# Local attention: where the softmax division is done, and by which engine

## The chip, the cores and the metric

The kernel runs on one core of a Trainium2 chip. The metric is the device time of one execution in microseconds (us). The engines are TensorE (PE; its weight loads are listed as PEld), VectorE (DVE), ScalarE (ACT), GpSimd (POOL) and SyncE (SP), which issues the transfers. Each engine runs its own instructions in order and waits on semaphores.

## The reference, cut to what matters

An input of 8 sequences x 1024 tokens x 256 features goes through a dense attention, then through a feed-forward part that is a small transformer of two layers. Each of its layers has this local attention, with 8 heads of 64, over windows of 128 tokens that see their own and the preceding window:

```python
q = l2norm(q) * qs
k = l2norm(k) * ksc
q, k = rotary_xpos(q, k)
sim = jnp.einsum('bhwid,bhwjd->bhwij', bq, bk)      # 128 x 256 for a head and a window
sim = jnp.where(mask, -jnp.finfo(sim.dtype).max, sim)
attn = jax.nn.softmax(sim, axis=-1)
out = jnp.einsum('bhwij,bhwjd->bhwid', attn, bv)
x = x + o @ wo
h = shift_token(x)      # then layer norm, w1, gelu gate, w2, residual
```

The softmax divides each row of the exponentials by its sum. The division is by a number per query and head, so it may also be applied to the rows of the result `out`.

## The kernel before

All arithmetic of this part is in float32. The program has two stages. The first is the dense attention of the 8 sequences; no line of it is touched. The second walks over 4 pairs of sequences and 8 windows of 128 tokens in each (`windows`, with hardware loops over windows 1 to 6 and over the pairs), so 32 windows. In each window it makes two **turns**, one for each layer, and in a turn both sequences of the pair are worked on, as streams X and Y with their own buffers and their own four PSUM banks (`bk` is 0 for X and 4 for Y; a bank holds 128 x 512 float32). Y runs about half a turn behind X.

The order of the work is written by hand for every engine. On PE it is the string in `half` (line 258): steps with the prefix X or Y, where a Y step before the bar belongs to the preceding turn's layer. The steps are `uT` (transpose the input, L734), `q01`, `q2a`, `q2b` and `q0a`, `q0b` (projection to q, k, v, L743), `t` (transpose q and k, L755), `s0` to `s3` (scores, two heads each, L766), `p` (see below), `woa`, `wob` (output projection, L791), `sh` (token shift, L797), `h` (transpose the normed hidden rows, L802), `w1a`, `w1b` (L811) and `w2` (L718). DVE, ACT and POOL have their `turn` functions, which call `blk` by names:

- DVE: F and U (residual after w2, L1203; evict the transposed input, L1228), A2 (sum of squares L1237, rotary products L1238 and L1242, their sums L1247, k times its inverse norm L1251), B1 (evict k, L1256), B2 to B2c (mask, scale and row maximum of the scores, L1267), **B3** (the division), C1 to C3 (residual and layer norm; C3 writes hl, L1307), D1, D2 (gate, L1323). `ln0` and `ln0_end` (L1185 to L1197) are the layer norm of the next window's input, in layer-1 turns only; `finish` writes the result.
- ACT: A (squares of q and k into the buffer pT, L888), B (evict q, L898), V (evict v), E (the exponentials of the 8 heads with their row sums z, L906), C (evict the transposed probabilities and the attention result), H and D (evict hlT, gelu, L929).
- POOL: A (inverse norms of q and k, a power of -0.5, L1520), C (copy k and v of this window to the place of the preceding one, L1532, L1533), D (power for the layer norm, L1540), ln0.

The probabilities go as follows. E leaves in `big` the undivided exponentials of a head, 128 queries x 256 keys, and their sum in a column of z. In B3 DVE takes, for each pair of heads, the reciprocals of two sums (L1279) and multiplies each head's 128 x 256 by its own (L1282), and raises s_pn. PE's step `p` waits for s_pn pair by pair, transposes the 16 blocks of 128 x 128 (L774) into banks bk to bk+3; ACT evicts each bank to pT (L913); PE multiplies with v (L782, two heads side by side on 64 partitions each), so that the result stands transposed in bank bk: partition = feature of two heads, columns = 4 pairs x 128 queries. ACT evicts it to oT (L916), and `woa` waits for that. Two of those order strings matter here, on PE

```python
            for step in ("Xw2 Ys2 XuT Ys3 Xq01 Yp Xq2a Ywoa Ywob Xt Ysh Xq2b Xs0 Xs1 Xs2 Yh Xs3 Yw1a Yw1b "
                         "Xp | Yw2 Xwoa YuT Xwob Yq0a Xsh Yq0b Yq2a Xh Yq2b Xw1a Yt Xw1b Ys0 Ys1").split():
```

and on DVE, where the first part of a turn runs F U (X), B2b B2c (Y), finish (X, in layer-0 turns), B3 (Y), A2 (X), C1 (Y), B1 (X), C2 (Y) and so on, and the second part B2b B2c B3 (X), D2 (Y), ln0, F U (Y), C1 (X). ACT's order in a turn is E (Y), A (X), C (Y), B V E (X), D (Y), C (X), A (Y), H (X), V (Y), D (X), B (Y).

## Time and profile before

| | us |
|---|---|
| median of 3 runs | 5743.0 (5729.33 to 5743.41) |
| the profiled execution, its own time | 5745.48 |
| its span, first to last instruction | 5743.6 |
| PE, DVE, ACT, POOL busy | 5265.5, 4255.0, 2725.2, 1022.7 |
| mean granted TensorE clock | 0.967 |

The span is the time between the first and the last instruction. The busy time of PE adds records that overlap, with ends that are modelled, so its share isn't a measure of how fully the engine works. The rows further below give a start, a length in us, the engine, the line of the kernel and the tensors (out<-in); the bracket at the end of a row is the idle time of the engine before it and who ended it.

### The profile page before, as it was taken

The numbers are of one execution on the slowest core, as the hardware profiler recorded it, in microseconds if no ns is written. First come the engines' busy times: TensorE is split into PE (matmuls) and PEld (weight loads), VectorE is DVE, ScalarE is ACT, GpSimd is POOL, SyncE is SP. The second block draws the span as 40 slices with busy tenths as digits, with TensorE's granted clock in tenths as the row PEclk, the third lists the DMA queues.
The fourth block names the chain that finished last, engine by engine and source line by source line (L and its number), as shares of the span: only waits on it lengthen the run. The fifth ranks groups of instructions, "written<-read, shape, count | busy, mean of one in ns | idle before, by whom it ended". The sixth has DMA issues, their size and how long they took to land.

```text
span 5743.6 us, 93748 instructions
## 1 busy us (share of the span) xinstructions
PE 5265.5 (92%) x29772; PEld 3081.9 (54%) x29772; DVE 4255.0 (74%) x11183; ACT 2725.2 (47%) x5409; POOL 1022.7 (18%) x1341
## 2 busy tenths in 40 slices
PE   4989898989898988899999999999999999999998
PEld 1232323232323232577777777776777776777776
DVE  5878686878687876677777777777777777777776
ACT  0535353535353545444444444454454454444544
POOL 1010100101010100222222222222222222222221
PEclk7989898999898999999999999999999999999999
DMA  4332322232323130000000000000000000000000
GB/s 106 94 60 34 60 34 60 33 60 33 60 34 67 35 62 16 33 7 9 8 7 26 13 7 9 8 7 26 12 7 10 6 7 27 11 6 10 6 8 6
DMA packets 163936, 161.02 MB, mean 28 GB/s; under 512 B 26100, under 2 KB 155976, under 8 KB 163408
## 3 DMA queue, kind: packets, MB, share of 16 engines
q1 hardware_dynamic: 163536, 156.42, 13.1%
q8 instruction: 162, 2.65, 0.2%
q14 instruction: 238, 1.95, 0.1%
HBM read 111.48 MB, written 44.09 MB: 27 GB/s over the span
## 4 chain that ended last, share of the span: by engine, by line
PE 68%; DVE 19%; issue 6%; DMA 2%; SPq 2%; POOL 1%; ACT 1%; DVEq 0%; POOLq 0%; ACTq 0%
PE psum L811 13%; PE psum L743 9%; PE psum L613 8%; DVE mx L1071 8%; PE psum L583 7%; PE psum L718 6%; PE psum L782 4%; PE psum L791 4%; PE psum L603 4%; PE psum L774 3%; PE psum L766 3%; PE psum L755 2%; DVE big_s L1267 2%; PE psum L552 2%; DMA stack<-parts_d 1%
## 5 line engine op out<-in xcount | busy, mean ns | idle before, releaser
L1071 DVE TENSOR_REDUCE mx<-psum 128x1 f32<-128x512 f32 x2048 | 1323.2, 686 | 338.9 <-PE psum L583 334.6
L865 ACT ACTIVATE pr<-psum 128x1024 f32<-128x1024 f32 x1024 | 1000.2, 1021 | 1061.3 <-PE psum L603 1061.2
L583 PE MATMUL psum<-stack 96*128 96x512 bf16 x2048 | 833.7, 413 | 187.4 <-DVE mx L1071 89.7
L906 ACT ACTIVATE big_s<-big_s,mxl_s 128x256 f32<-128x256 f32 x1024 | 507.5, 496 | 656.1 <-DVE mxl_s L1275 656.1
L811 PE MATMUL psum<-hlT_s,w_sb 128*128 128x128 f32 (+1 forms) x6144 | 786.9, 281 | 24.3 <-DVE hlT_s L1312 21.9
L811 PEld LDWEIGHTS psum<-hlT_s,w_sb 128*128 128x128 f32 (+1 forms) x6144 | 693.0, 180 | 158.2 <-ACT hlT_s L921 55.3
L743 PE MATMUL psum<-wqkv_sb,uT_s 128*128 128x512 f32 x1536 | 748.7, 610 | 1.0 <-DVE uT_s L1228 1.0
L583 PEld LDWEIGHTS psum<-stack 96*128 96x128 bf16 x2048 | 198.8, 97 | 979.4 <-DVE mx L1071 866.4
L603 PE MATMUL psum<-stack 99*128 99x512 bf16 x2048 | 628.3, 390 | 19.8 <-issue 18.3
L613 PE MATMUL psum<-pr,vg 128*32 128x512 f32 x4096 | 549.4, 610 | 0.4 <-ACT pr L865 0.4
L766 PE MATMUL psum<-kT_s,qz_s 128*128 128x256 f32 x2048 | 517.9, 391 | 0.0
L1267 DVE CUSTOM_DVE_ANT_0 big_s<-psum,mask_s,rn_s 128x256 f32<-128x256 f32 x1024 | 437.3, 476 | 11.4 <-PE psum L766 5.9
L766 PEld LDWEIGHTS psum<-kT_s,qz_s 128*128 128x128 f32 x2048 | 368.1, 192 | 112.5 <-ACT qz_s L898 48.8
L1520 POOL TENSOR_TENSOR rn_s<-ss_s,neghalf 128x8 f32<-128x8 f32 x256 | 419.8, 1655 | 19.0
L888 ACT ACTIVATE pT_s<-psum 128x1024 f32<-128x1024 f32 x128 | 131.1, 1024 | 568.2 <-PE psum L743 566.7
L718 PE MATMUL psum<-w_sb,pT_s 128*128 128x256 f32 (+1 forms) x1536 | 390.2, 396 | 6.5 <-issue 4.7
L743 PEld LDWEIGHTS psum<-wqkv_sb,uT_s 128*128 128x128 f32 x1536 | 265.5, 192 | 230.5 <-issue 198.7
L603 PEld LDWEIGHTS psum<-stack 99*128 99x128 bf16 x2048 | 197.1, 100 | 278.5 <-issue 75.7
L1282 DVE TENSOR_SCALAR big_s<-big_s,rz_s 128x256 f32<-128x256 f32 x1024 | 315.5, 351 | 18.3
L718 PEld LDWEIGHTS psum<-w_sb,pT_s 128*128 128x128 f32 (+1 forms) x1536 | 271.0, 189 | 100.8 <-issue 59.1
L1323 DVE SCALAR_TENSOR_TENSOR pT_s<-psum,b_sb,pT_s 128x128 f32<-128x128 f32 (+1 forms) x768 | 209.2, 342 | 123.2 <-ACT pT_s L929 115.3
L929 ACT ACTIVATE pT_s<-psum,b_sb 128x128 f32<-128x128 f32 (+1 forms) x768 | 216.5, 367 | 167.9 <-PE psum L811 167.2
(166 smaller groups left out, 6534.4 us busy)
## 6 DMA issues: line engine op xcount, KB each, us to landing
stack<-parts_d SPq DMA_DIRECT2D x384, 128.0 KB, 6.4
parts_d<-parts SPq DMA_DIRECT2D x64, 384.0 KB, 2.5
hn<-in_x SPq DMA_DIRECT2D x8, 1024.0 KB, 9.2
xr<-in_x SPq DMA_DIRECT2D x8, 1024.0 KB, 5.7
x_d<-xr SPq DMA_DIRECT2D x8, 1024.0 KB, 4.4
tab<-tab_d SPq DMA_DIRECT2D x32, 256.0 KB, 2.6
mask_s<-in_mask SPq DMA_DIRECT2D x64, 128.0 KB, 2.3
out_x<-o_s SPq DMA_DIRECT2D x64, 128.0 KB, 1.7
```

The lines of the kernel that those rows point to most:

```text
L583: pe.matmul(psum[:, 6 + kh, :], stack[0:KS, g % 2, 0, u % 2, h, a * P:(a + 1) * P], stack[0:KS, g % 2, 1, kh, h, :], start=True, stop=True ...
L603: mm = pe.matmul(psum[:, h, :], stack[0:KS + PART, (u // 2) % 2, 1, kc // 4, h, (kc % 4) * P:(kc % 4 + 1) * P], stack[0:KS + PART, (u // 2 ...
L613: mm = pe.matmul(psum[h * VW:(h + 1) * VW, 4 + u % 2, :], vg[:, (u // 2) % 2, kc, h, :], pr[:, e % 2, h, :], start=(kc == 0), stop=(kc == ...
L718: mm = pe.matmul(psum[:, bk, 0:D], hid[0:rows, cc, :], w2_sb[0:rows, l, cc, :], start=(cc == 0), stop=(cc == FC - 1))
L743: mm = pe.matmul(psum[:, bk + m, :], w["uT"][:, l, k * (P + 1):k * (P + 1) + P], wqkv_sb[:, l, k, m * INNER:(m + 1) * INNER], start=(k == ...
L766: mm = pe.matmul(psum[:, bk + h // 2, (h % 2) * 2 * P:(h % 2 + 1) * 2 * P], w["qz"][:, h, :], w["kT"][:, l, h // 2, :], start=True, stop=True)
L811: mm = pe.matmul(psum[0:rows, bk + 1 + m // 4, (m % 4) * P:(m % 4 + 1) * P], w1_sb[:, l, k, col:col + rows], w["hlT"][:, k, :], start=(k = ...
L865: act.activation(pr[:, e % 2, 2 * pair:2 * pair + 2, :], psum[:, 2 * pair:2 * pair + 2, :], ACT.Exp, scale=DH ** -0.5).then_inc(s_exp, 1)
L906: ins = act.activation(w["big"][:, h, :], w["big"][:, h, :], ACT.Exp, bias=w["mx"][:, h:h + 1], accum_out=w["z"][:, h:h + 1])
L1071: dve.tensor_reduce(mx[:, u % 2, m, kh:kh + 1], psum[:, 6 + kh, :], AX.X, ALU.max).then_inc(s_max, 1)
L1267: ins = dve.tensor_tensor_reduce(out=w["big"][:, h, :], in0=psum[:, bk + h // 2, (h % 2) * 2 * P:(h % 2 + 1) * 2 * P], in1=w["mask"][:], s ...
L1520: gp.tensor_tensor(w["rn"][:, half_h], w["ss"][:, half_h], neghalf[:, 0:LH], ALU.pow).then_inc(w["s_rn"], 1)
```

## The change

B3 no longer divides the probabilities: PE transposes them undivided, as soon as the exponentials of a pair are there. DVE takes all 8 reciprocals at once. A new block R on POOL repeats each of them 64 times into a new tile rzx (128 queries x 8 heads x 64). In the middle of `p`, after the second of four groups of products, PE transposes rzx in 4 blocks of 128 x 128 into bank bk+1, whose probabilities ACT has evicted by then: that gives the reciprocals in the layout of the result. ACT copies this bank to oT in place of the result. A new block B4 on DVE multiplies the result in bank bk with it into oT, which `woa` waits for. On DVE, the two sums and the product of A2 become a block A3, and B4 stands between them for Y; for X, B4 stands behind D2 of Y. On POOL, R of Y stands first in a turn and R of X behind C of Y.

```diff
--- before.py
+++ after.py
@@ -180,6 +180,7 @@
                 z=tmp(f"z_s{s}", [P, LH]),
                 rz=tmp(f"rz_s{s}", [P, LH]),
                 o=tmp(f"o_s{s}", [P, D]),
+                rzx=tmp(f"rzx_s{s}", [P, LH, LD]),
             ) | {"bk": 4 * s} for s in range(2)]
 
         psum = ctx.enter_context(nc.psum_tensor("psum", [P, 8, HALF], F32))
@@ -242,7 +243,7 @@
         for s in range(2):
             S[s].update({"s_" + n: sem(f"s{s}_{n}") for n in (
                 "mask_in ln0_ag ln0_rs ln0 uT_ps carry uT qkv sq vev ssum "
-                "rn rope kn qkT_ps qz kT s_ps sm exp rz pn pT_ps pT o_ps oT kvprev "
+                "rn rope kn qkT_ps qz kT s_ps sm exp rz rzx r_ps rsb pT_ps pT o_ps oT kvprev "
                 "wo_ps u1 sh_ps sh ub ln_ag ln_rs hl hl_ps hlT g_ps gelu act w2_ps u2 "
                 "oo out").split()})
         X, Y = S
@@ -769,7 +770,7 @@
                 elif name == "p":
                     for h in range(LH):
                         if h % 2 == 0:
-                            pe.wait_ge(w["s_pn"], n * 4 + (h // 2 + 1))
+                            pe.wait_ge(w["s_exp"], n * 4 + (h // 2 + 1))
                         for kb in range(2):
                             mm = pe.transpose(psum[:, bk + h // 2, (2 * (h % 2) + kb) * P:(2 * (h % 2) + kb + 1) * P],
                                               w["big"][:, h, kb * P:(kb + 1) * P], ident[:])
@@ -782,6 +783,12 @@
                                 mm = pe.matmul(psum[(h % 2) * LD:(h % 2 + 1) * LD, bk, m * P:(m + 1) * P],
                                                w["v"][:, l, kb, h * LD:(h + 1) * LD], w["pT"][:, h, kb, :],
                                                start=(kb == 0), stop=(kb == 1))
+                        if m == 1:
+                            pe.wait_ge(w["s_rzx"], n + 1)
+                            for r in range(LH // 2):
+                                rr = pe.transpose(psum[:, bk + 1, r * P:(r + 1) * P],
+                                                  w["rzx"][:, 2 * r:2 * r + 2].rearrange("p h d -> p (h d)"), ident[:])
+                            rr.then_inc(w["s_r_ps"], 1)
                     mm.then_inc(w["s_o_ps"], 1)
                 elif name in ("woa", "wob"):
                     if name == "woa":
@@ -912,9 +919,9 @@
                         act.wait_ge(w["s_pT_ps"], n * 4 + m + 1)
                         act.activation(w["pT"][:, 2 * m:2 * m + 2], psum[:, bk + m, :]
                                        .rearrange("p (h k n) -> p h k n", h=2, k=2), ACT.Copy).then_inc(w["s_pT"], 1)
-                    act.wait_ge(w["s_o_ps"], n + 1)
-                    act.activation(w["oT"][:].rearrange("p a n -> p (a n)"), psum[:, bk, :], ACT.Copy) \
-                        .then_inc(w["s_oT"], 1)
+                    act.wait_ge(w["s_r_ps"], n + 1)
+                    act.activation(w["oT"][:].rearrange("p a n -> p (a n)"), psum[:, bk + 1, :], ACT.Copy) \
+                        .then_inc(w["s_rsb"], 1)
                 elif name == "H":
                     act.wait_ge(w["s_hl_ps"], n + 1)
                     for k in range(DC):
@@ -1242,6 +1249,8 @@
                         ins = dve.tensor_tensor(rs[:, :, :, lo:lo + hd], qk[:, :, :, hi:hi + hd],
                                                 tab[:, l, 2:4, lo:lo + hd].unsqueeze(2).broadcast_to([P, 2, LH, hd]), ALU.mult)
                     ins.then_inc(w["s_rope"], 1)
+                elif name == "A3":
+                    rot = flat[:, 0:2 * INNER].rearrange("p (a h d) -> p a h d", a=2, d=LD)
                     dve.wait_ge(w["s_rope"], n * 4 + 2)
                     for a in range(2):
                         dve.tensor_tensor(flat[:, a * INNER:(a + 1) * INNER], flat[:, a * INNER:(a + 1) * INNER],
@@ -1274,13 +1283,13 @@
                         dve.wait_ge(w["s_sm"], n * 4 + (a // 2 + 1))
                         dve.tensor_scalar(w["mx"][:, a:a + 4], w["mx"][:, a:a + 4], -1.0, None, ALU.mult).then_inc(w["s_sm"], 1)
                 elif name == "B3":
-                    for m in range(4):
-                        dve.wait_ge(w["s_exp"], n * 4 + m + 1)
-                        dve.reciprocal(w["rz"][:, 2 * m:2 * m + 2], w["z"][:, 2 * m:2 * m + 2]).then_inc(w["s_rz"], 1)
-                        dve.wait_ge(w["s_rz"], n * 4 + m + 1)
-                        for h in (2 * m, 2 * m + 1):
-                            ins = dve.tensor_scalar(w["big"][:, h, :], w["big"][:, h, :], w["rz"][:, h:h + 1], None, ALU.mult)
-                        ins.then_inc(w["s_pn"], 1)
+                    dve.wait_ge(w["s_exp"], n * 4 + 4)
+                    dve.reciprocal(w["rz"][:], w["z"][:]).then_inc(w["s_rz"], 1)
+                elif name == "B4":
+                    oT = w["oT"][:].rearrange("p a n -> p (a n)")
+                    dve.wait_ge(w["s_rsb"], n + 1)
+                    dve.wait_ge(w["s_o_ps"], n + 1)
+                    dve.tensor_tensor(oT, psum[:, bk, :], oT, ALU.mult).then_inc(w["s_oT"], 1)
                 elif name == "C1":
                     dve.wait_ge(w["s_wo_ps"], n + 1)
                     dve.tensor_tensor(w["u"][:], psum[:, bk + 1, 0:D], (w["u0"] if l == 0 else w["u"])[:], ALU.add) \
@@ -1341,6 +1350,9 @@
                     blk("B3", Y, *before)
                 blk("A2", X, l, t, it)
                 if prev:
+                    blk("B4", Y, *before)
+                blk("A3", X, l, t, it)
+                if prev:
                     blk("C1", Y, *before)
                 blk("B1", X, l, t, it)
                 if prev:
@@ -1356,6 +1368,7 @@
                 blk("B3", X, l, t, it)
                 if prev:
                     blk("D2", Y, *before)
+                blk("B4", X, l, t, it)
                 if l == 1 and ahead:
                     for s in range(2):
                         ln0(S[s], s, t_next, it + 1)
@@ -1368,6 +1381,7 @@
                 if l == 1 and ahead:
                     ln0_end(Y, 1, t_next, it + 1)
                 blk("A2", Y, l, t, it)
+                blk("A3", Y, l, t, it)
                 if prev and l == 0:
                     finish(Y, 1, t_before, it - 1)
                 blk("B1", Y, l, t, it)
@@ -1400,7 +1414,7 @@
             for name in ("B2b", "B2c"):
                 blk(name, Y, 1, t, last)
             finish(X, 0, t, last)
-            for name in ("B3", "C1", "C2", "C3", "D1", "D2"):
+            for name in ("B3", "B4", "C1", "C2", "C3", "D1", "D2"):
                 blk(name, Y, 1, t, last)
             finish_layer(Y, 1, last * 2 + 1)
             finish(Y, 1, t, last)
@@ -1521,6 +1535,10 @@
                     gp.wait_ge(w["s_rn"], n * 4 + 3)
                     gp.nop(nofuse=True)
                     gp.tensor_scalar(w["rn"][:, 0:LH], w["rn"][:, 0:LH], 8.0, 1.0, ALU.mult, ALU.mult).then_inc(w["s_rn"], 1)
+                elif name == "R":
+                    gp.wait_ge(w["s_rz"], n + 1)
+                    gp.nop(nofuse=True)
+                    gp.tensor_copy(w["rzx"][:], w["rz"][:].unsqueeze(2).broadcast_to([P, LH, LD])).then_inc(w["s_rzx"], 1)
                 elif name == "C":
 
                     gp.wait_ge(w["s_o_ps"], n + 1)
@@ -1541,10 +1559,13 @@
 
             def turn(l, t, it, prev=True, ahead=True):
                 before = (0, t, it) if l == 1 else (1, NT - 1 if is_window(t, 0) else t - 1, it - 1)
+                if prev:
+                    blk("R", Y, *before)
                 blk("A", X, l, t, it)
                 if prev:
                     blk("D", Y, *before)
                     blk("C", Y, *before)
+                blk("R", X, l, t, it)
                 if l == 1 and ahead:
                     for w in S:
                         ln0(w, it + 1)
@@ -1569,7 +1590,7 @@
                 turn(0, t, it)
                 turn(1, t, it, ahead=not (is_window(t, NT - 1) and isinstance(i, int)))
             windows(gp, window)
-            for name in "DC":
+            for name in "RDC":
                 blk(name, Y, 1, NT - 1, PAIRS * NT - 1)
```

## Rows read from the trace of the kernel before

**Rows 1.** The page, busy us (share of span) xinstructions, whole run

```profile
PE 5265.5 (92%) x29772; PEld 3081.9 (54%) x29772; DVE 4255.0 (74%) x11183; ACT 2725.2 (47%) x5409; POOL 1022.7 (18%) x1341
```

**Rows 2.** The two stages by windows: us, busy us (records) per engine, clock, DMA

```profile
0.00:2300.00 2300.00, 1973.68 (x9548) 659.99 (x9548) 1716.11 (x3311) 1073.45 (x1184) 214.88 (x181) 0.93 0.28 53
...
2300.00:5743.60 3443.60, 3291.86 (x20224) 2421.93 (x20224) 2538.91 (x7872) 1651.76 (x4225) 807.78 (x1161) 0.99 0.04 11
```

**Rows 3.** Instruction groups by shape: out<-in xcount | busy us, mean ns | idle before

```profile
L774 PE MATMUL psum<-ident,big_s 128*128 128x128 f32 x2048 | 270.2, 278 | 11.1 <-DVE big_s L1282 5.3
...
L1282 DVE TENSOR_SCALAR big_s<-big_s,rz_s 128x256 f32<-128x256 f32 x1024 | 315.5, 351 | 18.3
...
L1279 DVE RECIPROCAL rz_s<-z_s 128x2 f32<-128x2 f32 x512 | 81.6, 159 | 0.1
...
L1242 DVE TENSOR_TENSOR big_s<-psum,tab 128x512 f32<-128x512 f32 x256 | 163.5, 680 | 0.0
...
L1532 POOL COPY v_s<-v_s 128x512 f32<-128x512 f32 x112 | 70.3, 628 | 3.4
...
L1482 POOL TENSOR_TENSOR vg<-hn,zt 128x512 f32<-128x512 f32 x32 | 33.8, 1057 | 1396.3 <-PE psum L613 927.6 <-DVE zt L1066 468.7
```

**Rows 4.** The chain of waits, 5108 to 5212 us: start us, us, what

```profile
5139.13 1.75 PE psum L774 x16
...
5191.03 0.62 DVE big_s L1282 x2
```

**Rows 5.** Timeline, Y's attention in a layer-1 turn: start us, us, engine line

```profile
5134.95 0.42 DVE L1228 COPY uT_s<-psum 128x256 f32<-128x256 f32 x1
...
5135.43 0.30 PEld L743 LDWEIGHTS psum<-wqkv_sb,uT_s 128*128 128x128 f32 x2 [0.24 <-DVE uT_s L1228]
...
5138.97 1.91 PE L774 MATMUL psum<-ident,big_s 128*128 128x128 f32 x16
...
5139.33 1.03 ACT L888 ACTIVATE pT_s<-psum 128x1024 f32<-128x1024 f32 x1
...
5140.46 1.22 DVE L1237 TENSOR_REDUCE ss_s<-pT_s 128x16 f32<-128x1024 f32 x1 [0.30 <-ACT pT_s L888]
...
5140.90 2.13 PE L782 MATMUL psum<-pT_s,v_s 128*64 128x128 f32 x32
...
5143.92 1.89 PE L791 MATMUL psum<-wo_sb,oT_s 128*128 128x256 f32 x8
...
5144.04 1.29 DVE L1247 TENSOR_TENSOR big_s<-big_s 128x512 f32<-128x512 f32 x2
...
5146.81 0.69 DVE L1256 COPY kT_s<-psum 128x512 f32<-128x512 f32 x1 [0.41 <-PE psum L755]
```

**Rows 6.** Timeline, X's products to Y's next transposes in a layer-1 turn

```profile
5160.79 1.97 PE L782 MATMUL psum<-pT_s,v_s 128*64 128x128 f32 x32
...
5161.32 0.41 DVE L1185 BATCH_NORM_STATS2 x1n_s<-xs 128x6 f32 x1
...
5164.01 0.42 DVE L1197 TENSOR_TENSOR u_s<-u_s,modF 128x256 f32<-128x256 f32 x1
...
5165.77 0.42 DVE L1203 TENSOR_TENSOR u_s<-psum,u_s 128x256 f32<-128x256 f32 x1 [1.33 <-PE psum L718]
...
5166.63 0.38 PE L734 MATMUL psum<-ident,u_s 128*128 128x128 f32 x2
```

**Rows 7.** Timeline, Y's attention in a layer-0 turn

```profile
5190.98 2.83 PE L774 MATMUL psum<-ident,big_s 128*128 128x128 f32 x16
...
5191.29 1.03 ACT L888 ACTIVATE pT_s<-psum 128x1024 f32<-128x1024 f32 x1
...
5193.02 1.21 DVE L1237 TENSOR_REDUCE ss_s<-pT_s 128x16 f32<-128x1024 f32 x1
...
5196.60 1.89 PE L791 MATMUL psum<-wo_sb,oT_s 128*128 128x256 f32 x8
```

## The prediction

> **What bounds the kernel now.** I read the page's busy shares first [rows 1]: PE is recorded busy for 92% of the span and DVE for 74%. Then the two stages by windows [rows 2]: the first 2300 us are the dense attention, whose instructions the change does not touch; the other 3443.6 us hold all of it, with PE at 3291.86 us (96%), DVE at 2538.91 (74%) and weight loads at 2421.93 (70%), at a granted clock of 0.99. A busy PE proves little, since its records overlap: one transpose is recorded at 278 ns [rows 3], while the chain of waits shows 16 of them passing in 1.75 us [rows 4], 0.109 us each. So I went on to the chain and the timeline of one steady window of tokens, 5108 to 5212 us. The chain runs through PE almost everywhere. It leaves PE in two kinds of place: behind DVE's kT copy at 5146.81 [rows 5], a stretch of layer norm and masking that the change leaves alone, and in the layer-0 turn behind DVE's divisions [rows 4], where the 16 transposes stretch from 1.91 us to 2.83 us [rows 5, 7] because they follow the divisions pair by pair.
>
> The stage has 32 windows of tokens, each of two turns (layer 0, layer 1), and each turn has the step "p" twice, for stream Y early and for stream X late: 128 executions (1024 divisions, 8 each) [rows 3]. I cost the four kinds apart.
>
> **Removed and added, each time.** DVE loses eight divisions at 351 ns and four reciprocals at 159 ns, at most 3.4 us together [rows 3]; it gains one reciprocal (an 8-wide one; I take 0.16) and one 128x512 multiply that reads PSUM, nearest L1242 at 680 ns. DVE is relieved by at most 2.6 us, 333 us in all. PE gains four 128x128 transposes: at 0.109 us each, with 0.02 us taken for the break between weight shapes, 0.46 us. The bounds are 0.44 (four at 0.109) and 1.11 us (four at the recorded 278 ns, if nothing overlapped); I take the first kind since sixteen neighbours of the same form pass at that pace. ACT keeps its count: it copies the spread reciprocals instead of the result, 0.60 us either way. POOL gains one 128x512 copy with a repeated input: between 0.63 (L1532, plain copy) and 1.06 us (L1482, two inputs, one repeated) [rows 3]; I take 0.63. No DMA is added or moved, and SP's queue is as it was. The dense stage: 0.
>
> The rows put a transpose at 0.109 us in a stream. [...]
>
> **Where the new waits fall.** B3 now waits for all eight exponentials; behind it on DVE stands A2 of X, which needs ACT's squares, and ACT makes those after the last exponential anyway: nothing. PE's wait for the spread reciprocals holds two of the four groups of products and q2a; DVE's wait in B4 holds A3 and C1, or ln0 and F; ACT's wait for them ends before its old one did; POOL's wait in R holds A, whose input comes later. Four cases, read from the timeline.
>
> (A) Y in a layer-1 turn [rows 5]. The transposes already ran without a stall. The new p ends about 0.35 us later (part of the 0.46 falls into the wait for ACT's evictions: the products took 2.13 us here and 1.97 elsewhere). But the multiply B4 now stands in DVE's queue behind A2 of X, which cannot begin before ACT's squares (end 5140.36; A2's first row at 5140.46) and whose parts before the adds last until 5144.04. B4 thus runs from 5144.04 to 5144.72. The output projection started at 5143.92; now its weight load can follow B4 by 0.06 us (L1228 ends at 5135.37, the load behind it starts at 5135.43), at 5144.78, and I take 0.1 us more because PE stands and no load is ahead. Behind B4 the adds (A3) slip by its length, yet they end under the projection. The kT copy, and with it the DVE-paced stretch, slips by the same amount: +0.95 us.
>
> (B) X in a layer-1 turn [rows 6]. PE is the path: +0.46. DVE ran the next window's layer norm (ln0) well ahead of F (5165.77), which PE's next transpose (L734, 5166.63) waits for. Now B4 of X stands ahead of ln0, waiting for the products (end 5162.76, new 5163.2). It ends about 5163.95; ln0 with its trip to POOL needs 3.11 us (5161.32 to 5164.43), so F starts at 5167.06 instead of 5166.2 (its old place plus 0.46). That is 0.86 late, of which the first half of the projection covers about half: +0.45 more. Together +0.9 us.
>
> (C) Y in a layer-0 turn [rows 7]. The stall goes: the transposes can run at their pace from 5190.98. The squares end at 5192.32 as before (ACT's order is unchanged), A2 starts 0.1 behind them at 5192.42 instead of 5193.02, B4 3.58 us later as in (A), at 5196.0, and the projection can load at 5196.74, where it ran at 5196.60, again with the 0.1: +0.24 us. So the 0.9 us that the stall cost is handed to B4. What is late next is ACT's squares and the DVE work behind them.
>
> (D) X in a layer-0 turn. As B, but no ln0: B4 fits in DVE's idle time before F. +0.46 us.
>
> The reciprocal copy on POOL is free by this timeline: in (A) ACT is past the last exponential at 5139.33, the copy could be done by 5140.4, and PE asks for it after two groups of products, near 5141.9; in the other cases there is more room. It costs as much as it is late beyond that 1.5 us.
>
> **The sum.** 0.95 + 0.90 + 0.24 + 0.46 = 2.55 us per window, times 32 is 82 us; the first turn and the last lack some of the neighbours, so I take 80. The profiled execution took 5745.5 us, 2.5 above the median of 5743.0: 5825 against it, 5823 against the median.
>
> **Rivals.** (1) The waits at B4 cost nothing of their own (the reordered rope work or the next turn takes them up), and only PE's added work counts: 128 times 0.46 is 59 us: 5802. For it: the stage is PE-paced in three of four cases. Against: in (A) DVE's queue has no gap before 5144.04. Chance 0.24.
>
> (2) DVE is the real bound and PE has room: then the 0.92 us that the stall in (C) costs (2.83 less 1.91) comes back in each of 32 windows, and the transposes slip into PE's gaps: 5743 less 29 is 5714, faster. It decides if B4 of Y does not wait behind A2, or if PE's idle 4% lies beside p. For it: PE's weight loads are busy for only 70% of the stage, less than DVE's 74%. Against it: the chain has PE back to back around (B) and (D). [...] Chance 0.06.
>
> (3) A tie: the stall in (C) comes back in full and the transposes cost their 0.46, with (A) hiding its own: 32 times (0.46 times 2 less 0.92) is 0: 5743. Chance 0.06.
>
> (4) POOL's copy is late: with its repeated input it takes some 2.5 us or queues behind other work, beyond the 1.5 us of room. Then PE stands about 1 us in p for Y in both turns, 64 us on top of rival 1, partly instead of the wait at B4: about 5865. Nothing in the trace shows a copy that slow; L1482 is the slowest of its size. Chance 0.09.
>
> My forecast has 0.55. The range goes from below rival 1 to near rival 4: 5780 to 5855; the lower end is PE's added work at its lower bound (56 us) with half of the stall in (C) regained (15), the upper end is the forecast with one more us in each window (a worse case of the two waits at B4). A measurement of this kernel tells 0.3%, about 17 us, from no change. Faster 0.06, same 0.06, slower 0.88.
>
> **What the changed profile should show.** L1282 gone; four transposes reading rzx, with PE busy up by 512 records; the two p steps for Y without the stretch of 2.83 us; the multiply B4 starting right behind the two L1242-like rows in Y's case; PE or its weight load idle before the projection, released by B4 (none or ACT before); F of Y released later in layer-1 turns; POOL's copy under 1.1 us with no PE wait on rzx. The stage grows by 2.5 us a window, most in the layer-1 turn. I am wrong if PE waits on POOL, if the four transposes take over 0.6 us, or if the period of a window stays at its present length although B4 stands where I put it.

## The result, and the profile after

The changed kernel took 5807.47 us (median of 4 runs, 5807.23 to 5810.63) beside 5741.9 us of the kernel before in the same job: a ratio of 1.012, 95% interval 1.0104 to 1.0136. It is slower by some 65 us, where the forecast was 80. The profiled execution took 5807.49 us with a span of 5805.7, against 5743.6 before, so the two spans differ by 62.1 us. The page's busy line and its line on instruction transfers (their number, MB and share of the DMA engines):

```profile
PE 5348.2 (92%) x30284; PEld 3131.0 (54%) x30284; DVE 4000.3 (69%) x9903; ACT 2728.2 (47%) x5409; POOL 1088.8 (19%) x1469
...
q14 instruction: 159, 1.30, 0.1%
```

PE has the 512 added records, and DVE fell from 74% of the span to 69% [rows 1]: DVE was relieved of 255 us and the kernel is slower. The second stage by windows, as [rows 2]:

```profile
2300.00:5805.70 3505.70, 3374.43 (x20736) 2471.32 (x20736) 2284.19 (x6592) 1653.29 (x4225) 872.65 (x1288) 0.99 0.04 11
```

The granted clock is the same 0.99. The cut at 2300 us is the same for both kernels, so this window holds all of the growth by its making. What the stage alone grew is counted further below, from its first products with v. The groups of instructions by shape (busy us, mean ns | idle ahead of them and what ended it), to be read beside [rows 3]:

```profile
L798 PEld LDWEIGHTS psum<-wo_sb,oT_s 128*128 128x128 f32 x1024 | 179.0, 190 | 88.4 <-DVE oT_s L1292 51.0 <-issue 20.9
...
L1292 DVE TENSOR_TENSOR oT_s<-psum,oT_s 128x512 f32<-128x512 f32 x128 | 88.0, 687 | 144.5 <-PE psum L783 144.5
L789 PE MATMUL psum<-ident,rzx_s 128*128 128x128 f32 x512 | 84.5, 288 | 0.0
L1541 POOL COPY rzx_s<-rz_s 128x512 f32<-128x512 f32 x128 | 79.9, 625 | 1155.6 <-DVE rz_s L1287 1155.6
```

B4 (L1292) takes 0.687 us, POOL's copy 0.625, and PE is never idle ahead of the new transposes (L789): their idle is 0.0, so POOL's copy is never late. The weight loads of the output projection (L798) now stand 51.0 us for B4. The chain of waits of the changed kernel in a layer-1 turn (start us, us, what) answers to [rows 4]; first Y's attention up to the kT copy (L1265, before L1256), then X's up to the next q (L744):

```profile
5184.48 1.75 PE psum L775 x16
...
5187.40 0.59 PE psum L789 x4
...
5190.06 1.94 PE psum L798 x8
...
5192.91 0.69 DVE kT_s L1265
...
5205.07 1.90 PE psum L775 x16
5206.97 1.02 PE psum L783 x16
5207.99 0.59 PE psum L789 x4
5208.58 1.05 PE psum L783 x16
...
5215.16 0.96 PE psum L744 x2
```

The chain of the kernel before, from X's transposes to the next q:

```profile
5158.96 1.90 PE psum L774 x16
5160.86 1.90 PE psum L782 x32
...
5167.88 0.54 PE psum L743
```

From marks like these each of the prediction's four cases can be read. (A) Y in layer 1, transposes to kT copy: 7.68 us before (5139.13 [rows 4] to 5146.81 [rows 5]), 8.43 after: +0.75. (B) X in layer 1: 8.92 before (5158.96 to 5167.88), 10.09 after (5205.07 to 5215.16): +1.17. (D) X in layer 0, the same marks: 8.92 before (5211.65 to 5220.57), 9.66 after (5259.06 to 5268.72): +0.74. (C) Y in layer 0, where the stall begins ahead of the transposes, so that the mark is the q step (L743, now L744) before them. Timeline of the kernel before, then of the changed one:

```profile
5187.40 3.70 PE L743 MATMUL psum<-wqkv_sb,uT_s 128*128 128x512 f32 x8
...
5199.50 0.69 DVE L1256 COPY kT_s<-psum 128x512 f32<-128x512 f32 x1 [0.55 <-PE psum L755]
```

```profile
5234.67 3.70 PE L744 MATMUL psum<-wqkv_sb,uT_s 128*128 128x512 f32 x8
...
5238.20 1.91 PE L775 MATMUL psum<-ident,big_s 128*128 128x128 f32 x16
...
5243.90 1.99 PE L798 MATMUL psum<-wo_sb,oT_s 128*128 128x256 f32 x8
...
5246.90 0.69 DVE L1265 COPY kT_s<-psum 128x512 f32<-128x512 f32 x1 [0.54 <-PE psum L756]
```

That is 12.10 us before and 12.23 after: +0.13. The transposes take 1.91 us instead of 2.83 [rows 7], but the projection still starts 5.70 us behind their start (5238.20 to 5243.90), where it was 5.62 (5190.98 to 5196.60 [rows 7]). The sum of the four cases is 2.79 us a window. More timeline rows of the changed kernel (what an instruction waited for stands in brackets) show where POOL and DVE stand in (A), and PE in (B):

```profile
5185.03 0.62 POOL L1541 COPY rzx_s<-rz_s 128x512 f32<-128x512 f32 x1 [11.59 <-DVE rz_s L1287]
...
5185.81 1.22 DVE L1244 TENSOR_REDUCE ss_s<-pT_s 128x16 f32<-128x1024 f32 x1 [0.92 <-ACT pT_s L895]
...
5189.27 0.68 DVE L1292 TENSOR_TENSOR oT_s<-psum,oT_s 128x512 f32<-128x512 f32 x1
...
5190.01 1.59 PEld L798 LDWEIGHTS psum<-wo_sb,oT_s 128*128 128x128 f32 x8 [0.77 <-DVE oT_s L1292]
...
5213.85 0.44 PE L735 MATMUL psum<-ident,u_s 128*128 128x128 f32 x2 [0.21 <-DVE u_s L1210]
```

The copy on POOL is ready at 5185.65, 1.7 us before PE reads it. B4 of Y runs as soon as A2's last product leaves DVE, 3.46 us behind A2's start, and the projection's weights load 0.06 us behind B4's end.

Yet 32 windows of 2.79 us are 89 us, not 62. The difference is in the kernel before. The **period** of a window is the distance between the same products in two successive windows. Before, in the second pair (timeline, layer-1 products of Y):

```profile
4291.16 2.12 PE L782 MATMUL psum<-pT_s,v_s 128*64 128x128 f32 x32
...
4397.32 2.13 PE L782 MATMUL psum<-pT_s,v_s 128*64 128x128 f32 x32
```

That is 106.16 us, whereas the windows of the last pair take 104.57; the rows of the prediction came from the last pair. After, in both places, 107.36, here in the second pair:

```profile
4322.02 1.15 PE L783 MATMUL psum<-pT_s,v_s 128*64 128x128 f32 x16
...
4429.38 1.15 PE L783 MATMUL psum<-pT_s,v_s 128*64 128x128 f32 x16
```

The window loop is in the program twice: once inside the loop over the first three pairs (windows 1 to 6 of each pair) and once for the last pair. A loop of six passes returns to its start five times, which makes 15 returns in the first three pairs. In the kernel before, each of these 15 periods is 106.1 to 107.2 us, while the first pair's period that holds the loop's entry and no return is 104.65. At such a return DVE stands at the loop's start with no semaphore to account for it, and PE waits for DVE:

```profile
4337.56 0.42 DVE L1203 TENSOR_TENSOR u_s<-psum,u_s 128x256 f32<-128x256 f32 x1 [2.97 <-issue]
...
4338.13 0.41 PE L734 MATMUL psum<-ident,u_s 128*128 128x128 f32 x2 [1.19 <-DVE u_s L1203]
```

In the last pair the same DVE row waits 1.33 us for PE [rows 6] and no longer. Beside it, the page of the kernel before has more transfers of instructions, and the DMA view of the one window from 4291.16 to 4397.32 us has five of them:

```profile
q14 instruction: 238, 1.95, 0.1%
...
q14 instruction: 5, 0.04, 0.1%
```

The page of the changed kernel has 159, and its window from 4322.02 to 4429.38 us has none; neither has a window of the last pair before (5244 to 5348 us). Of the five, three fall between 4334.59 and 4345 us, about the start of the loop at 4337.56: one in the 2.97 us for which DVE stands, one in the 2.4 us behind them, one in the 5 us behind those. The profile doesn't say for which engine a transfer of instructions is. So there were two theories to test: what the change costs, and the author's, which these rows alone don't show, that DVE stands at the loop's start for transfers of its own instructions, and that this comes and goes with the place of the loop in DVE's stream of instructions. The runs with memsets further below bear on it: with 0, 83, 86 and 160 more instructions on DVE, and nothing changed on another engine, the kernel before has 238, 164, 239 and 265 transfers on q14, while those on the other queue of instructions, q8, stay at 162, and its stall at a return in the first three pairs is 1.6 us, none, 2.4 to 3.3 and 4.4.

### The profile page after: what moved, and what is told of

Read it like the earlier page. It is cut to its first block, busy times and chain, and to the rows that moved or that the text cites. A ratio compares the mean times of both kernels' runs of the same rounds, so it can differ in the third digit from the quotient of the medians.

```text
span 5805.7 us, 93822 instructions
## 1 busy us (share of the span) xinstructions
PE 5348.2 (92%) x30284; PEld 3131.0 (54%) x30284; DVE 4000.3 (69%) x9903; ACT 2728.2 (47%) x5409; POOL 1088.8 (19%) x1469
## 4 chain that ended last, share of the span: by engine, by line
PE 71%; DVE 17%; issue 6%; DMA 2%; SPq 2%; POOL 1%; ACT 0%; DVEq 0%; POOLq 0%; ACTq 0%
PE psum L818 13%; PE psum L744 11%; DVE mx L1078 8%; PE psum L614 8%; PE psum L584 7%; PE psum L719 5%; PE psum L783 5%; PE psum L767 4%; PE psum L604 4%; PE psum L775 4%; PE psum L798 4%; PE psum L756 2%; PE psum L553 2%; PE psum L789 1%; DVE big_s L1276 1%
## 5 line engine op out<-in xcount | busy, mean ns | idle before, releaser
L744 PE MATMUL psum<-wqkv_sb,uT_s 128*128 128x512 f32 x1536 | 747.7, 610 | 1.0 <-DVE uT_s L1235 1.0
L604 PE MATMUL psum<-stack 99*128 99x512 bf16 x2048 | 630.3, 391 | 20.6 <-issue 18.5
L744 PEld LDWEIGHTS psum<-wqkv_sb,uT_s 128*128 128x128 f32 x1536 | 264.1, 192 | 230.1 <-issue 198.2
L1541 POOL COPY rzx_s<-rz_s 128x512 f32<-128x512 f32 x128 | 79.9, 625 | 1155.6 <-DVE rz_s L1287 1155.6
```

What stands on the lines that cost most here:

```text
L604: mm = pe.matmul(psum[:, h, :], stack[0:KS + PART, (u // 2) % 2, 1, kc // 4, h, (kc % 4) * P:(kc % 4 + 1) * P], stack[0:KS + PART, (u // 2 ...
L744: mm = pe.matmul(psum[:, bk + m, :], w["uT"][:, l, k * (P + 1):k * (P + 1) + P], wqkv_sb[:, l, k, m * INNER:(m + 1) * INNER], start=(k == ...
```

## Experiments on the cost of the change

The first three kernels here, and the one with 60 memsets below, were executed once each, so their times are read together with their periods, which repeat within 0.02 us in one execution wherever no return stalls.

**No transposes on PE.** The wait and the signal stay, and the four transposes are left out, so that the result is multiplied by what stands in the bank.

```diff
                         if m == 1:
                             pe.wait_ge(w["s_rzx"], n + 1)
-                            for r in range(LH // 2):
-                                rr = pe.transpose(psum[:, bk + 1, r * P:(r + 1) * P],
-                                                  w["rzx"][:, 2 * r:2 * r + 2].rearrange("p h d -> p (h d)"), ident[:])
-                            rr.then_inc(w["s_r_ps"], 1)
+                            mm.then_inc(w["s_r_ps"], 1)
```

> The changed kernel without its four PE transposes of the spread reciprocals: the ACT copy takes the bank as it stands, so the result is multiplied by old probabilities; all other instructions and waits stay. Theory (PE's added work sets the cost; the copy on POOL and the multiply on DVE are covered): in the layer-0 turn X's part shrinks by 0.74 us to the 8.92 us of before, and Y's two parts fall until DVE's queue position of the multiply takes over, some 0.1 to 0.6 us each; a window of tokens goes from 107.3 to about 105.1 us, the kernel to about 5737. Rival (the new waits through POOL and DVE are the cost): the window stays above 106.8 and the kernel above 5790.

Measured: 5764.76 us, periods of 105.88. Neither the theory nor the rival had named these numbers. The transposes cost 107.37 - 105.88 = 1.49 us a window, 48 us in 32 windows; 1.31 of the 2.79 are left without them. The times differ by 43 us only, because this execution reached its first products with v 7 us later (2344.50 us against 2337.36). Read by **steps**, the distances from one execution of the products with v to the next, the two that hold X's own attention (B and D) each lose 0.7 us, and the two that hold Y's (A and C) lose nothing: 20.6 and 20.7 us with the transposes and without. The timeline of this kernel in case A shows why:

```profile
5153.19 1.22 DVE L1241 TENSOR_REDUCE ss_s<-pT_s 128x16 f32<-128x1024 f32 x1 [0.92 <-ACT pT_s L892]
...
5153.63 2.17 PE L783 MATMUL psum<-pT_s,v_s 128*64 128x128 f32 x32
...
5156.65 0.68 DVE L1289 TENSOR_TENSOR oT_s<-psum,oT_s 128x512 f32<-128x512 f32 x1
...
5157.39 1.99 PE L795 MATMUL psum<-wo_sb,oT_s 128*128 128x256 f32 x8 [0.54 <-DVE oT_s L1289]
```

PE's products end sooner, but B4 stands 3.46 us behind A2's start as before, and the projection 0.74 behind that. For Y the price is B4's place in DVE's queue; PE's added work hides ahead of it.

**Transposes behind all four groups of products.**

```diff
-                        if m == 1:
-                            pe.wait_ge(w["s_rzx"], n + 1)
...
                     mm.then_inc(w["s_o_ps"], 1)
+                    pe.wait_ge(w["s_rzx"], n + 1)
+                    for r in range(LH // 2):
+                        rr = pe.transpose(psum[:, bk + 1, r * P:(r + 1) * P],
+                                          w["rzx"][:, 2 * r:2 * r + 2].rearrange("p h d -> p (h d)"), ident[:])
+                    rr.then_inc(w["s_r_ps"], 1)
```

> The changed kernel with the four transposes behind all four groups of products instead of between the second and the third. Theory (each change between products and transposes on PE costs about 0.15 us beyond the four transposes' 0.44): X's step has one change less, and its part of the layer-0 turn falls from 9.66 to about 9.5 us; Y's parts get longer, because ACT's copy and DVE's multiply now follow the end of the step: 0.6 us later with only q2a to cover it, about 0.7 us for each of the two. Window about 108.4 us, kernel about 5842. Rival (the extra over 0.44 us is the wait for POOL's copy): X's part stays at 9.66 or falls by the full 0.3.

Measured: 5830.15 us, periods of 108.13, 0.76 more than those of the changed kernel. The direction was right, and the expectation was 12 us too high: the two steps that hold Y's own attention grew by 0.4 us each (20.6 to 21.0 and 20.7 to 21.1) and not by 0.7. PE by itself gains by the order, as timeline rows of X's attention in a layer-1 turn show (products, then w2 behind the transposes, then the next turn's first transposes of X):

```profile
5227.54 1.97 PE L783 MATMUL psum<-pT_s,v_s 128*64 128x128 f32 x32
...
5229.93 2.95 PE L719 MATMUL psum<-w_sb,pT_s 128*128 128x256 f32 x12
...
5234.88 0.44 PE L735 MATMUL psum<-ident,u_s 128*128 128x128 f32 x2 [0.95 <-DVE u_s L1209]
```

The same in the changed kernel:

```profile
5206.90 1.09 PE L783 MATMUL psum<-pT_s,v_s 128*64 128x128 f32 x16
...
5209.53 3.05 PE L719 MATMUL psum<-w_sb,pT_s 128*128 128x256 f32 x12
```

From the first product to w2 it is 2.39 us against 2.63: the transposes in the middle, with one change of work more, take PE 0.24 us longer than the same transposes at the end. But ACT's copy and B4 now come behind all of it, the layer norm and F behind them, and PE waits 0.95 us for F where it waited 0.21.

**ln0 ahead of B4 of X** in the layer-1 turn:

```diff
-                blk("B4", X, l, t, it)
                 if l == 1 and ahead:
                     for s in range(2):
                         ln0(S[s], s, t_next, it + 1)
                     ln0_end(X, 0, t_next, it + 1)
+                blk("B4", X, l, t, it)
```

> The changed kernel with the multiply for X moved behind the next window's layer norm (ln0) on DVE, in layer-1 turns. Theory (X's part of the layer-1 turn pays 0.43 us because ln0, and behind it F, stands behind the multiply): this part falls from 10.09 to 9.66 us, 31 times, 13 us: kernel about 5794. Rival (the extra 0.43 us has another source, such as ln0's trip to POOL behind the new copy there): no change, 5807.

Measured: 5794.14 us, as expected; periods of 106.93, 0.44 less. F no longer waits for the layer norm; it has PE's release again, as in [rows 6]:

```profile
5203.39 0.43 DVE L1210 TENSOR_TENSOR u_s<-psum,u_s 128x256 f32<-128x256 f32 x1 [1.47 <-PE psum L719]
```

So the 2.79 us divide into 1.49 for X's transposes (B and D, 0.74 each), 0.44 for the order of B4 and ln0, and the remaining 0.86 for B4 in Y's path (0.75 in A and 0.13 in C by the marks).

**finish moved away from the divisions, without the change.** In the layer-0 turn finish of X (0.43 us twice) stands on DVE right ahead of B3 of Y, whose divisions the stretched transposes of [rows 7] follow.

```diff
                     if l == 0:
-                        finish(X, 0, t_before, it - 1)
                     blk("B3", Y, *before)
...
                 blk("B3", X, l, t, it)
+                if prev and l == 0:
+                    finish(X, 0, t_before, it - 1)
```

> The kernel before with the store of X's result (finish) moved on DVE from ahead of Y's divisions to behind X's divisions, in layer-0 turns; the arithmetic is the same. Theory (the stall at Y's transposes in the layer-0 turn, 0.92 us, comes from this step ahead of B3, and PE's work alone is then left): the 16 transposes take 1.9 instead of 2.83 us, a window falls by up to 0.9 us, the kernel by up to 29 us: about 5715. Rival (ACT's exponentials and squares bind next, whatever DVE does): less than a third of it, 5733 or more.

Measured: 5721.86 us (5712.35 to 5726.26), ratio 0.9955 (0.9938 to 0.9971). Windows of the last pair take 103.93 instead of 104.57, those with a return in the first three pairs still 1.6 to 1.9 more. An order alone gives back 0.64 of the 0.92 us by which the transposes were stretched, at no cost to PE. What holds the other 0.28 was not tested.

**Both moves in the changed kernel**, as in the two diffs above.

> The changed kernel with both moves: B4 of X behind ln0 and ln0_end in the layer-1 turn (alone 5794) and finish of X behind B3 of X in the layer-0 turn, which in the kernel before took 5744 to 5722. Theory: in the kernel before, finish stood ahead of the divisions that the transposes waited for; in the changed kernel B3 of Y is one reciprocal, ahead of which DVE idles for 1.1 us, and the transposes wait for ACT alone. So moving finish brings nothing here: about 5794 us, steps as in the run with ln0 first (32.7, 20.6, 32.8, 20.8). Rival (finish delays the path in the changed kernel too): 20 to 29 us less, about 5768.

Measured: 5793.15 us (5791.65 to 5793.93), ratio 1.0085 (1.0068 to 1.0102), periods of 106.93. As the theory had it, finish costs nothing here. The timeline of the changed kernel had shown the room for it, an idle DVE behind finish (L1219):

```profile
5237.05 0.42 DVE L1219 TENSOR_TENSOR o_s<-o_s,xs 128x256 f32<-128x256 f32 x1 [0.17 <-DVE o_s L1217]
5238.59 0.20 DVE L1287 RECIPROCAL rz_s<-z_s 128x8 f32<-128x8 f32 x1 [1.11 <-ACT big_s L913]
```

## Experiments on the place of the loop

All of these add one-element memsets on DVE ahead of the second stage, which push the loops along in DVE's stream. A memset is recorded at 0.059 us, and the 160 of the longest shift stand between 2290.1 and 2294.3 us, where DVE then still waits 11.69 us for a DMA; with 60 it waits 14.17 us, and in the kernel before 14.87 (two of the expectations call it some 100 us, which no trace shows). The diff is that of the run with 83:

```diff
+        spare = res("spare", [1, 83])
...
+            for k in range(83):
+                dve.memset(spare[:, k:k + 1], 0.0)
```

**60 in the changed kernel.**

> The changed kernel with 60 one-element memsets on DVE ahead of the second stage, where DVE waits some 100 us for data anyway: they move the place of DVE's loops among its instructions and do no work. Theory (the loop over the windows is fetched again in each pass when it crosses one block of instructions too many; the change shortened the loop from 333 to 295 DVE instructions and so lost a stall of about 1.2 to 1.6 us in 18 windows): the stall is back in the windows of the first three pairs of sequences, with more transfers in the instruction queue, and the kernel takes about 5832. Rival (the stall went because DVE has less work in a window, not because of where the loop stands): 5807, windows of 107.3 us throughout.

Measured: 5891.66 us, 84 more than the changed kernel for 60 memsets, with 260 transfers. The stall came by placement alone, as the theory had it, but the size was three times too small: the step over the loop's start grew from 33.2 to some 38.4 us at the returns in the first three pairs and to 34.6 in the last. Fifteen returns at 5.2 us and five at 1.4 are 85 us, the 84 that were measured. The row at the loop's start (timeline):

```profile
4315.99 0.42 DVE L1211 TENSOR_TENSOR u_s<-psum,u_s 128x256 f32<-128x256 f32 x1 [5.31 <-issue]
```

**160 in the kernel before.**

> The kernel before with 160 one-element memsets on DVE ahead of the second stage, inside a wait of some 100 us; nothing else differs. Theory (instruction fetch at the loop's place): the windows of the first three pairs fall from 106.1 to 104.5 us like those of the last pair, the instruction queue has some 80 transfers fewer, and the kernel gets faster by 18 times 1.5, 27 us: about 5715. Rival (the stall belongs to the nested loop, whose counters need more instructions): no change, 5742.

Measured: 5793.08 us (5788.05 to 5802.43), ratio 1.0086 (1.0069 to 1.0102), 265 transfers. The expectation was wrong: the shift made both loops stall, with windows of 108.9 to 109.7 us at the returns in the first three pairs and of 105.83 to 105.91 in the last. That both the stall and the count of transfers moved with nothing but DVE's instructions is what the theory says of their source.

**160 with finish moved.**

> The kernel before with both: the 160 memsets and the later finish. If the two gains are separate they add: 5742 less 27 less 29, about 5686. If either theory is wrong its part is missing: 5713 to 5715.

Measured: 5786.32 us, ratio 1.0071 (1.0054 to 1.0088), 265 transfers. Both loops stall here too. In the last pair the windows with a return take 105.2 us against some 105.85 without the later finish, so the 0.6 us of the order is still there.

**86 in the kernel before, and 86 with finish moved.** The 86 was the author's estimate, from the places of the loops that had been run by then.

> The kernel before, with 86 one-element memsets on DVE ahead of the second stage, so that DVE's window loops lie 86 instructions further on in its stream. The shifts by 60 and by 160 made things worse (260 and 265 instruction transfers against 238). [...] Then the stall of some 1.6 us at the start of the first 18 windows' loops is gone: about 5743 - 18 x 1.55 = 5715 us, windows of 104.5 in all four pairs, about 160 instruction transfers. [...]

> The kernel before with finish of X moved behind B3 of X (as in b_finish_late, 5722 us) and the 86 memsets. If the two gains are apart, as the periods of b_finish_late say (33.7 for its first three pairs' loops against 32.1 in the last pair), it is 5722 - 18 x 1.6 = about 5693 us with about 160 instruction transfers, faster than both kernels by 0.8 per cent of the kernel before. Rival: the placement theory is wrong, and it stays at 5722 or goes above it.

Measured: 5776.34 us (5775.25 to 5781.59), ratio 1.0056 (1.004 to 1.0073), and 5754.65 us (5748.55 to 5770.81), ratio 1.0021 (1.0012 to 1.0031), both with 239 transfers. The expectations were wrong again. In both, the last pair's windows stayed free of the stall, as they are without the shift (104.57 and 103.94 us), but the stretched ones took 107 to 108 us in the first instead of 106. The loop's start in the second pair of the first of them:

```profile
4361.59 0.42 DVE L1204 TENSOR_TENSOR u_s<-psum,u_s 128x256 f32<-128x256 f32 x1 [4.10 <-issue]
```

By then ten loops had been seen. The table has their first instruction, counted in the program's stream for DVE with waits and register instructions, their length, and the usual stall at a return (from the step over the loop's start):

```
kernel               first three pairs      last pair
before  (333 long)   1569   1.6 us          2550   none
after   (295)        1542   none            2411   none
after + 60           1602   5.2 us          2471   1.4 us
before + 160         1729   4.4 us          2710   1.2 us
before + 86          1655   2.4 to 3.3      2636   none
```

One rule was then fitted to them. It is the author's supposition, and no trace shows a block: the stream is fetched in blocks of equal size, and a loop is free where it lies within the blocks that are held. Among blocks of 16 to 256 instructions and any number of them held, only one choice fits all ten loops: three blocks of 128 instructions, with a border at 67, counted modulo 128. (If a few instructions past the loop's end are counted with it, the border lies as many behind 67, and blocks of 129 and of 72 instructions fit as well.) The page has the size of a transfer, 8.2 KB by its 1.95 MB in 238, but no run here shows how many instructions one brings. By the rule only shifts of 77 to 85, below 128, free both loops of the kernel before.

**83 in the kernel before, and 83 with finish moved.**

> The kernel before with 83 one-element memsets on DVE ahead of the second stage, three fewer than the shift that cost 32 us. A count over the ten loops seen so far (each with its place in DVE's instruction stream, its length of 333 or 295 and whether its passes are stretched) has one solution among blocks of 16 to 256 instructions: a pass is free of the stall where the loop lies within three blocks of 128 instructions, with a border at 67 or a few behind it (counted from the start of the stream, modulo 128). By it the first loop of before (start 1569) lies across four, and the shifts that free both loops are 77 to 85 and no others; 86, run before, missed by one. So theory: steps of 33.0 us instead of 34.6 in the first three pairs too, some 160 instruction transfers, and 5743 - 18 x 1.6 = about 5714 us. Rival (the fit is chance): within 5 us of the run with 86, 5770 to 5780 us, or anyway no less than 5743.

> finish of X moved behind B3 of X, with the 83 memsets. Theory: 5722 less 18 x 1.6 = about 5693 us, with steps of 32.1 in all four pairs and some 160 instruction transfers. Rival: as with the 86 memsets, 5750 or more.

Measured: 5715.11 us (5713.85 to 5719.42), ratio 0.9955 (0.9939 to 0.9972), and 5699.79 us (5695.49 to 5703.27), ratio 0.9926 (0.991 to 0.9943). The first is the theory's number, from nothing but three memsets fewer than the run that took 5776.34; the second is 7 us above the 5693 that was expected, which counted 18 stalls where there are 15. From the page of the kernel with 83:

```profile
q14 instruction: 164, 1.34, 0.1%
```

its loop's start, and two successive windows' products in the second pair:

```profile
4292.31 0.42 DVE L1204 TENSOR_TENSOR u_s<-psum,u_s 128x256 f32<-128x256 f32 x1 [1.33 <-PE psum L719]
```

```profile
4267.42 2.13 PE L783 MATMUL psum<-pT_s,v_s 128*64 128x128 f32 x32
...
4372.01 2.13 PE L783 MATMUL psum<-pT_s,v_s 128*64 128x128 f32 x32
```

That is 104.59 us, as in the last pair, and the DMA view of this window has no transfer of instructions. Now the cost can be counted from the stage's first products with v to the end of the span, without the stage ahead, whose length differs by several us from one execution to the next. Timeline rows of the kernel before, of the changed one and of the one with 83 memsets:

```profile
2339.40 1.97 PE L782 MATMUL psum<-pT_s,v_s 128*64 128x128 f32 x32
...
2337.36 1.09 PE L783 MATMUL psum<-pT_s,v_s 128*64 128x128 f32 x16
...
2334.73 1.97 PE L783 MATMUL psum<-pT_s,v_s 128*64 128x128 f32 x32
```

With spans of 5743.6, 5805.7 and 5713.7 us this leaves 3404.2, 3468.3 and 3379.0 us. The changed kernel is 89.3 us above the one with 83 memsets, which is 32 windows of 2.79; the kernel before is 25.2 us above it, which is 15 returns of 1.7.

The kernel with 83 memsets and finish moved beats both, by 0.7% the one before and by 1.9% the changed one, with the changed kernel's arithmetic nowhere in it. Its transposes follow the divisions in 1.91 us, as the timeline shows, where they took 2.83 [rows 7]:

```profile
5097.25 1.91 PE L775 MATMUL psum<-ident,big_s 128*128 128x128 f32 x16
```

## Why the prediction was right, and where it was not

**The direction and the place were right; the number was off by two errors of opposite sign.** With the loops of both kernels free of the stall, the change costs 5807.47 - 5715.11 = 92 us, and the forecast was 80, so the costs were 12 us too low. In the kernel before, the stalls at the returns cost 5743 - 5715 = 28 us (26 by the kernel before in the same job, 5741.28), which the changed kernel does not pay and the forecast did not know of. 92 less 28 is the 64 that was measured, 16 under the forecast. That the changed kernel's loops lie where they are free is luck: with 60 instructions more ahead of them it takes 5891.66 us, above the range's upper end of 5855.

**The four transposes** were set at 0.46 us and cost 0.74 in (B) and (D). The four alone take 0.59 us in the chain, 0.147 each, but the products around them grew too: 1.02 and 1.05 us instead of 1.90 together. The term was mis-sized by the changes from products to transposes and back, taken at 0.02 us, for which no row stood; the run with the transposes last, which has one change fewer, is 0.24 us shorter. The cost stayed within the bounds of 0.44 to 1.11. One of the prediction's signs of being wrong was that the four transposes take over 0.6 us: by their own stretch of 0.59 they do not, by what they cost they do. The trace records 288 ns of each and passes four in 0.59 us, so the upper bound, which added the recorded lengths up, was rightly not taken.

**(A)** was set at 0.95 and measured 0.75. B4's place was foreseen well: 3.58 us behind A2's start, measured 3.46. The 0.1 us added for a standing PE did not appear: the load follows B4 by 0.06. In the changed kernel PE's own work ends just then (5190.06 in the chain), so the chain names PE; only the run without the transposes shows that B4 sets the time alone.

**(B)** was set at 0.90 and measured 1.17, by the transposes' 0.28 more; the layer norm behind B4 was set at 0.45 and its removal brought 0.44.

**(C)** was set at 0.24 and measured 0.13, and the statement that the regained 0.9 us is handed to B4 held: the stretch of 2.83 became 1.91, and the projection still starts 5.70 us behind the transposes' start instead of 5.62.

**(D)** was set at 0.46 and measured 0.74.

The sum was 2.55 us a window against 2.79: each term's error is under 0.3, two too low and two too high. **POOL** cost nothing, as foreseen: its copy takes 0.625 us, where 0.63 was taken. DVE was relieved of 255 us, where the prediction had at most 333.

**The step that failed** is the one between window and kernel: "times 32". It took a window of the last pair for all 32 and set the sum against a kernel of which 15 other windows hold some 1.6 us of something else. The view that would have shown it is cheap: the start of one recurring instruction in each window. The line of 238 instruction transfers was on the page, and an idle of 2.97 us released by "issue" was in the trace.

**Rival 1** (5802) gave a number near the result, but its premise, that only PE's work counts, fails by the run without the transposes, which still took 5764.76 us, 50 more than the kernel before with its loops free (5715.11). **Rival 2** fell: DVE was relieved of 255 us and only the stall in (C) came back, to go to B4. That the weight loads are busy for 70% of the stage and DVE for 74% did not decide: the two engines wait for each other in a fixed order, in the kernel before F stands 1.33 us for PE's w2 [rows 6], in the changed one the projection's weight load stands 0.77 us for B4. **Rival 3** fell with it. **Rival 4** has no row for it: no wait of PE or its loads on rzx.

## What to carry to other kernels

An operation that is taken from a busy engine helps only where that engine's end of the work is on the path: DVE was relieved of 255 us, and the kernel took 64 more. Here the new multiply went to the same engine, one step nearer to the consumer, and its place in the queue cost more (0.86 us a window for Y and 0.44 for X) than the eight divisions' stretch of 0.92 us had. Before taking a dependency apart with new work, look what stands in the queue ahead of the late producer: moving finish brought 0.64 us a window (104.57 to 103.93) for nothing. And before a difference of half a per cent is put down to an edit, compare the period of every pass and the count of instruction transfers: here 60 memsets ahead of the loops cost 84 us, and 83 in the other kernel saved 28.

## What the runs showed of the hardware

A loop of 333 instructions on DVE ran free or stalled by some 1.2 to 4.4 us at each return (one of 295 by 1.4 to 5.2) by nothing but its place in the stream; over the kernel before that is a spread from 5715 to 5793 us, nearly the change's own 92. A stalled return brings five transfers of instructions, and a free one none: the view of one window has five, and the pages of the kernel before without and with 83 memsets differ by 238 - 164 = 74, which is 4.9 for each of the 15 returns. The rule foretold the shift by 83, after expectations of 160 and 86 had missed; the size of the block, the three that are held and the border are the fit of these runs. Why the stall varies from 1.2 to 5.2 us among loops that by the fit all lie across a fourth block stays open, though each of them brings five transfers: 260 - 159 = 101 for the 20 returns of the changed kernel with 60 memsets, 265 - 164 = 101 for the 20 of the kernel before with 160, 239 - 164 = 75 for the 15 with 86. A transfer is of 8.2 KB; how many instructions it brings, and how many are kept, no run here shows by itself.
